# Reciprocal rows of five softmax sums spread over the partitions by DMA instead of by TensorE, with their divisions set later

## The chip, the cores and the metric

The kernel runs on the eight cores of one Trainium2 chip. The batch of 16 is split over the cores, two elements to each, and the cores don't talk to each other. The metric is the time of the slowest core, in microseconds (us). Engines: PE is TensorE, DVE is VectorE, ACT is ScalarE, POOL is GpSimd, SP is SyncE, which here only issues DMAs.

## What is computed

A graph attention layer with twelve heads, an additive bias, a residual and a layer norm, all in float32:

```python
q, k, v = heads(x @ Wq.T), heads(x @ Wk.T), heads(x @ Wv.T + bv)   # x: (16, 512, 384), heads of 32
a = einsum('bnhd,bmhd->bhnm', q, k) * 384 ** -0.5 + adj[:, None]   # (16, 12, 512, 512)
a = where(all(a == 0, axis=-1)[..., None], -inf, a)
a = nan_to_num(softmax(a, axis=-1))
o = einsum('bhnm,bmhd->bnhd', a, v)
out = layernorm(x + o @ Wo.T + bo)                                 # over the last axis, eps 1e-5
```

## The kernel before

**Tiling.** A core holds two batch elements b. Its twelve heads go in three groups g of four heads a (4 x 32 columns are the 128 partitions), its 512 query rows in four tiles t of 128. One *unit* u is the softmax of one head over one tile: 128 query rows by 512 keys. A group of one element has 16 units (two halves of eight), the core 96.

**One step.** All engines run the same loop over steps s = 0 to 95, each in an order of its own that is written out by hand. On PE, step s makes the scores of unit s + 3 (`scores`, L588), then pieces of the product with V (`weigh_v`, L619, at the steps of the table `PV_AT`), then transposes the exponentials of unit s (`turn_p`, L599), then pieces of projections (the table `CHUNKS`, L491 and others). On DVE, step s takes the bias and row maximum of unit s + 2 (`row_max`, L810), then whatever tables put there: reciprocals of row sums (`RECIP_AT`), the DVE part of a projection that PE finished a step ago (`chunk`), a division (`DIVIDE_AT`), and last, for the units in `VECTOR_UNITS`, the copy of the transposed exponentials out of PSUM (`take_pt`, L949). ACT copies the other units (L765), then takes the exponential of unit s + 2 (L717), then does its own parts of the chunks, and last rounds a divided result (`ROUND_AT`, L756). Nothing overtakes on an engine: who waits on a semaphore holds up all that stands behind.

**The sums.** The products with V of one group of one element are a *sum* i. There are seven: sums 0 to 4 are whole groups of 512 columns, the last group is cut into halves, sums 5 and 6. The product stands transposed in the PSUM bank `o_bank`: 32 dimensions of four heads down the partitions, query rows along the columns. It must be divided by the softmax row sums, which stand the other way, with query rows down the partitions. The way of the reciprocals is this:

1. DVE takes the reciprocals of sum i (`reciprocals`, L886), POOL multiplies in a mask for dead rows (`spread`, L412 to L423) and copies each of the 16 columns 32 times side by side into `recip_heads` (L428).
2. PE transposes `recip_heads` in four 128 x 128 pieces into a PSUM bank (`turn_recip`, L570; the `"r"` chunks, at steps 19, 37, 51, 67, 83 for sums 0 to 4 and 91 for sum 5), so that each head's reciprocals stand on its 32 partitions.
3. ACT copies the bank to `o_cols` (`take_recip`, L746), once the low part of sum i - 1 has been read out of it.
4. DVE multiplies `o_bank` by `o_cols` in place (`divide_o`, L923, or L920 and L921 in two halves for sums 1 and 4). PE's next product, `weigh_v(i + 1, 0)`, waits for that (`o_ready`), since it writes `o_bank` again.
5. ACT rounds the result to its high part (`round_o`, L756), POOL subtracts to get the low part (`low_part`, L434), and the output projection multiplies both.

**POOL's order** is written out too. Its end is `spread(4)`, `normalise(0, 1)`, `normalise(0, 2)`, `low_part(4)`, `spread(5)`, `normalise(0, 3)`, `low_part(5)`.

**SP's order** is one list of DMAs: loads, then `stack(b, g)`, which stacks the parts of keys and queries of a group into `kq_stack` by 12 DMAs (L318), with loads of the next bias rows (`load_adj_half`, L289) and residual (`load_resid`, L304) in between, and eight stores of the output at the end (L325). Its waits stand in this list as well.

Of the kernel before, what the change touches and what calls it, by code (L numbers as in the profile page):

```python
# [51 lines left out]
SLOTS = 4  # L52
KQ_SLOTS = 2
STACK_SLOTS = 2
PT_SLOTS = 3
# [48 lines left out]
RECIP_AT = [15, 30, 46, 62, 79, 88]  # L104
DIVIDE_AT = [23, 39, 56, 71, 85, 93]
ROUND_AT = [23, 39, 56, 76, 85, 94]

# [47 lines left out]
def build(nc, x_t, x, adj, w0, w1, w2, w3, w4, w5, w6, w7, bv, bo, out):  # L155
    weights = (w0, w1, w2, w3, w4, w5, w6, w7)
    with ExitStack() as ctx:
        def sb(name, shape, dt=F32):
            return ctx.enter_context(nc.sbuf_tensor(name, shape, dt))
# [4 lines left out]
        def sem(name):  # L164
            return ctx.enter_context(nc.semaphore(name))
# [23 lines left out]
        recip, recip_live = sb("recip", [P, UNITS_G]), sb("recip_live", [P, UNITS_G])  # L189
        recip_heads = sb("recip_heads", [P, UNITS_G, HD])  # L190
        bn, mv, variance = sb("bn", [P, NT, 6]), sb("mv", [P, NT, 2]), sb("variance", [P, NT, 1])
# [45 lines left out]
        recip_made, recip_ready, last_recip_ready = sem("recip_made"), sem("recip_ready"), sem("last_recip_ready")  # L237
        r_done, r_ready = sem("r_done"), sem("r_ready")
        o_ready, o_hi_ready, o_lo_ready, last_o_hi_ready, last_o_lo_ready = sem("o_ready"), sem("o_hi_ready"), sem("o_lo_ready"), sem("last_o_hi_ready"), sem("last_o_lo_ready")
        proj_done, residual_added, stats_made, mean_made = sem("proj_done"), sem("residual_added"), sem("stats_made"), sem("mean_made")  # L240
        norm_scalars, variance_made = sem("norm_scalars"), sem("variance_made")
        last_rstd, y_ready, resid_ready = sem("last_rstd"), sem("y_ready"), sem("resid_ready")


        sums = [(b, g, (0, 1)) for b in range(B) for g in range(G)]
        sums = sums[:-1] + [(B - 1, G - 1, (0,)), (B - 1, G - 1, (1,))]
# [30 lines left out]
        def _(sp):  # L277
# [28 lines left out]
            def stack(b, g, between=None):  # L306
# [8 lines left out]
                for a in order:  # L315
# [4 lines left out]
                    if between and a == order[1]:  # L320
                        between()

            def store(b, t):
                sp.wait_ge(y_ready, NT * b + t + 1)
                sp.dma_start(out[b, t * P:(t + 1) * P, :], resid[:, b, t, :]).then_inc(stored, 16)  # L325
# [26 lines left out]
            load_resid(0)  # L352
            stack(0, 2)
            stack(1, 0, lambda: load_adj_half(1, 0))
            load_resid(1)
            load_adj_half(1, 1)
            stack(1, 1)
            stack(1, 2)
            for b in range(B):
                for t in range(NT):  # L360
                    store(b, t)
# [4 lines left out]
        def _(pool):  # L366
# [36 lines left out]
            def spread(i):  # L403
# [3 lines left out]
                own, of_all = sum_units(i)  # L407
                done = 6 * i
                pool.wait_ge(lin_read, G * b + g + 1)
# [12 lines left out]
                pool.wait_ge(recip_made, i + 1)  # L422
                nc.gpsimd.tensor_tensor(recip_live[:, own].rearrange("p (h n a) -> p h a n", a=A, n=PER_HALF), heads(recip[:, own]),  # L423
                                        heads(live[:, own]), ALU.mult).then_inc(stats, 1)

                wait(pool, r_done, i)
                pool.wait_ge(stats, done + 6)
                nc.gpsimd.tensor_copy(recip_heads[:, own, :], recip_live[:, own].unsqueeze(2).broadcast_to([P, own.stop - own.start, HD])).then_inc(recip_ready, 1)  # L428

# [47 lines left out]
        def _(pe):  # L477
# [85 lines left out]
            def turn_recip(i, bank):  # L563
                if i == LAST_SUM:
                    pe.wait_ge(last_recip_ready, 1)
                else:
                    pe.wait_ge(recip_ready, i + 1)
                cols = sum_cols(i)
                for t in range(cols.start // P, cols.stop // P):
                    last = pe.transpose(bank[:, t * P:(t + 1) * P], recip_heads[:, t * A:(t + 1) * A, :].rearrange("p a d -> p (a d)"), ident[:, :])  # L570
                last.then_inc(r_done, 1)
# [133 lines left out]
        def _(act):  # L705
# [35 lines left out]
            def take_recip(i, bank):  # L741
                cols = sum_cols(i)
                act.wait_ge(r_done, i + 1)

                wait(act, o_lo_ready, min(i, LAST_SUM - 1))
                nc.scalar.activation(o_cols[:, cols], bank[:, cols], ACT.Copy).then_inc(r_ready, 1)  # L746
# [56 lines left out]
        def _(dve):  # L803
# [97 lines left out]
            def last_spread():  # L901
                own, of_all = sum_units(LAST_SUM)
                dve.wait_ge(last_stats, 3)
                dve.wait_ge(recip_made, LAST_SUM + 1)
                nc.vector.scalar_tensor_tensor(recip_live[:, own].rearrange("p (n a) -> p a n", a=A), live[:, own].rearrange("p (a n) -> p a n", a=A), 1.0,
                                               recip[:, own].rearrange("p (a n) -> p a n", a=A), ALU.add, ALU.mult).then_inc(last_stats, 1)

                dve.wait_ge(r_done, LAST_SUM)
                dve.wait_ge(last_stats, 4)
                nc.vector.tensor_copy(recip_heads[:, own, :], recip_live[:, own].unsqueeze(2).broadcast_to([P, UNITS_H, HD])).then_inc(last_recip_ready, 1)  # L910

            def divide_o(i):
                b, g, halves = sums[i]
                cols = sum_cols(i)
                dve.wait_ge(r_ready, i + 1)
                dve.wait_ge(pv_done, i + 1)
# [119 lines left out]
```

## Time and profile before

| what | value |
|---|---|
| time, median of 3 runs | 165.43 us (165.34 to 165.45) |
| the profiled execution | 165.49 us, span of its slowest core 163.6 us |
| granted TensorE clock, mean by core | 0.990 to 0.999 |
| busy: PE, DVE, ACT, POOL | 155.5, 129.2, 120.0, 51.5 us |

The span runs from the first to the last instruction on the slowest core; the run's own time lies 1.9 us above it. Times in rows are counted from the span's start. A timeline's row gives the start, the duration, the engine, the line, the operation, what is written from what, and the number of instructions merged; brackets give the idle time before and what ended it.

### The profile page before, as it was taken

What the parts mean: (1) busy time and instruction counts of PE and PEld (TensorE: products, weight loads), DVE (VectorE), ACT (ScalarE), POOL (GpSimd) and SP (SyncE); (2) the same over time, 40 slices, a digit from 0 to 9 for tenths busy, and PEclk for the clock granted to TensorE, in tenths of its full rate; (3) what the DMA queues carried; (4) which work ended last, traced back from release to release, by engine and by line L of the source; (5) the groups of instructions that cost most, each with busy time, mean ns of one, the idle gap of its engine ahead of it and who ended that gap; (6) DMA issues with size and microseconds to landing.
All of it is one profiled execution on the core that took longest, in us unless ns stands there. A gap on an engine that the chain in (4) does not pass through costs nothing.

```text
span 163.6 us, 3454 instructions; the slowest of 8 cores (161.9 to 163.6 us)
## 1 busy us (share of the span) xinstructions
PE 155.5 (95%) x1023; PEld 114.2 (70%) x1023; DVE 129.2 (79%) x331; ACT 120.0 (73%) x291; POOL 51.5 (31%) x92
## 2 busy tenths in 40 slices
PE   7899999997999999999999999999999999999960
PEld 2377789885656878567885779984499945867760
DVE  0447489798557999848988889989799997998793
ACT  3457479989969998877986868966779867995200
POOL 2004203103899582000330002940000783641112
PEclk9999999999999999999999999999999999999999
DMA  4797999993299002568549800002950012010022
GB/s 138 218 285 192 256 245 166 273 238 81 54 274 240 14 4 64 128 182 179 160 101 227 193 0 0 4 2 64 201 119 4 0 50 96 4 50 0 4 96 96
DMA packets 10674, 19.23 MB, mean 118 GB/s; under 512 B 1696, under 2 KB 4768, under 8 KB 10656
## 3 DMA queue, kind: packets, MB, share of 16 engines
q1 hardware_dynamic: 10656, 19.01, 46.6%
q8 instruction: 9, 0.15, 0.4%
q14 instruction: 9, 0.07, 0.2%
HBM read 8.00 MB, written 1.57 MB: 58 GB/s over the span
## 4 chain that ended last, share of the span: by engine, by line
PE 85%; ACT 4%; DMA 4%; DVE 2%; issue 2%; SPq 1%; POOLq 0%; POOL 0%; ACTq 0%; DVEq 0%
PE turn_bank L599 27%; PE chunk_bank L491 21%; PE o_bank L619 14%; PE score_bank L588 13%; DMA x_cols<-x_t 4%; PE score_bank L491 3%; PE chunk_bank L570 2%; PE score_bank L582 2%; PE o_bank L491 1%; ACT p_rows L717 1%; PE chunk_bank L545 1%; PE chunk_bank L522 1%; DVE kq_parts L832 1%; PE turn_bank L522 1%; ACT kq_parts L731 1%
## 5 line engine op out<-in xcount | busy, mean ns | idle before, releaser
L717 ACT ACTIVATE p_rows<-p_rows,neg_max 128x512 f32<-128x512 f32 x96 | 68.6, 717 | 8.5 <-DVE neg_max L810 8.0
L810 DVE CUSTOM_DVE_ANT_0 p_rows<-score_bank,adj_rows 128x512 f32<-128x512 f32 x96 | 63.5, 681 | 0.5 <-PE score_bank L588 0.5
L599 PEld LDWEIGHTS turn_bank<-ident,p_rows 128*128 128x128 f32 x384 | 45.7, 140 | 22.5 <-ACT p_rows L717 8.7
L599 PE MATMUL turn_bank<-ident,p_rows 128*128 128x128 f32 x384 | 59.0, 276 | 0.3 <-ACT p_rows L717 0.3
L765 ACT ACTIVATE pt<-turn_bank 128x512 f32<-128x512 f32 x50 | 29.6, 592 | 16.4 <-PE turn_bank L599 15.9
L588 PE MATMUL score_bank<-kq_stack 96*128 96x512 f32 x92 | 40.3, 438 | 0.6 <-DMA kq_stack<-kq_parts 0.6
L949 DVE COPY pt<-turn_bank 128x512 f32<-128x512 f32 x46 | 31.7, 689 | 10.3 <-PE turn_bank L599 9.6
L619 PE MATMUL o_bank<-pt,v_rows 128*32 128x512 f32 (+1 forms) x224 | 24.6, 540 | 0.0
L588 PEld LDWEIGHTS score_bank<-kq_stack 96*128 96x128 f32 x92 | 17.4, 189 | 2.1 <-issue 1.3
L717 ACT ACTIVATION_READ_ACCUMULATOR p_rows<-p_rows,neg_max 128x1 f32 x96 | 18.2, 190 | 0.0
L434 POOL TENSOR_TENSOR ot_lo<-o_cols,ot_hi 128x512 fp32r<-128x512 f32 x3 | 3.9, 1290 | 31.1 <-ACT ot_hi L756 31.1
L491 PE MATMUL chunk_bank<-xt_hi,w_hi 128*128 128x512 f32 x27 | 12.4, 458 | 0.1
L384 POOL TENSOR_TENSOR w_lo<-pt,w_hi 128x384 fp32r<-128x384 f32 (+1 forms) x3 | 4.7, 1558 | 22.3 <-ACT w_hi L709 22.3
L434 POOL TENSOR_TENSOR xt_lo<-o_cols,xt_hi 128x512 fp32r<-128x512 f32 (+1 forms) x3 | 3.3, 1105 | 26.3 <-ACT xt_hi L756 26.3
L619 PEld LDWEIGHTS o_bank<-pt,v_rows 128*32 128x32 f32 x224 | 5.3, 108 | 8.6 <-issue 8.1
L491 PE MATMUL chunk_bank<-w_hi,xt_hi 128*128 128x384 f32 x27 | 10.7, 396 | 0.0
L491 PE MATMUL chunk_bank<-xt_hi,w_lo 128*128 128x512 f32 x27 | 10.7, 395 | 0.0
L491 PE MATMUL chunk_bank<-xt_lo,w_hi 128*128 128x512 f32 x27 | 10.6, 392 | 0.0
L491 PE MATMUL chunk_bank<-w_lo,xt_hi 128*128 128x384 f32 x27 | 9.1, 337 | 0.0
L491 PE MATMUL chunk_bank<-w_hi,xt_lo 128*128 128x384 f32 x27 | 9.1, 337 | 0.0
L810 DVE DVE_READ_ACCUMULATOR2_ANT neg_max<- 128x1 f32 x96 | 8.0, 83 | 0.0
L400 POOL TENSOR_TENSOR resid<-resid,bo_rows 128x1536 f32<-128x1536 f32 x2 | 7.0, 3501 | 0.0
(111 smaller groups left out, 208.6 us busy)
## 6 DMA issues: line engine op xcount, KB each, us to landing
kq_stack<-kq_parts SPq DMA_DIRECT2D x72, 128.0 KB, 3.8
adj_rows<-adj SPq DMA_DIRECT2D x8, 256.0 KB, 6.3
x_cols<-x_t SPq DMA_DIRECT2D x6, 256.0 KB, 8.3
resid<-x SPq DMA_DIRECT2D x2, 768.0 KB, 6.6
out<-resid SPq DMA_DIRECT2D x8, 192.0 KB, 1.9
pt<-w SPq DMA_DIRECT2D x6, 192.0 KB, 6.3
pt<-w SPq DMA_DIRECT2D x1, 576.0 KB, 8.4
resid<-w SPq DMA_DIRECT2D x1, 576.0 KB, 5.4
```

The source lines that it names most:

```text
L384: nc.gpsimd.tensor_tensor(w_lo[:, w, :, cols], w_raw(i), w_hi[:, w, :, cols].bitcast(F32), ALU.subtract).then_inc(w_lo_by_pool, 1)
L400: nc.gpsimd.tensor_tensor(resid[:, b], resid[:, b], bo_rows[:, :].unsqueeze(1).broadcast_to([P, NT, D]), ALU.add).then_inc(resid_ready, 1)
L434: nc.gpsimd.tensor_tensor(lo[:, g, cols], o_cols[:, cols], hi[:, g, cols].bitcast(F32), ALU.subtract).then_inc(o_lo_ready, 1)
L491: last = pe.matmul(dst, left[i][:, t, left_cols], right[j][:, t, right_cols], start=(t == 0 and i == j), stop=(t == G - 1 and i == 1))
L522: return pe.matmul(bank[:, :], weight(w)[part][:, t, 0:P], x_part[:, t, :], start=(t == 0 and part == 0 and x_part is xt_hi), stop=(t == G ...
L588: pe.matmul(bank[:, :], q_stack[:, slot, a, rows], k_stack[:, slot, a, :], start=True, stop=True).then_inc(scores_done, 1)
L599: last = pe.transpose(turn_bank[u % TURN_BANKS][:, m * P:(m + 1) * P], p_rows[:, u % SLOTS, m * P:(m + 1) * P], ident[:, :])
L619: last = pe.matmul(o_bank[a * HD:(a + 1) * HD, sum_cols(i)], v_rows[:, m, head:head + HD], keys, start=(m == 0), stop=(m == NT - 1), tile_ ...
L717: nc.scalar.activation(p_rows[:, u % SLOTS, :], p_rows[:, u % SLOTS, :], ACT.Exp, bias=neg_max[:, u:u + 1], scale=-1.0, accum_out=row_sum[ ...
L765: nc.scalar.activation(pt[:, h % PT_SLOTS, a, :, n2 * P:(n2 + 1) * P], turn_bank[u % TURN_BANKS][:, :].rearrange("p (m n) -> p m n", m=NT) ...
L810: nc.vector.tensor_tensor_reduce(p_rows[:, u % SLOTS, :], score_bank[u % SCORE_BANKS][:, :], adj_rows[:, t, :], -1.0, BIG, ALU.add, ALU.mi ...
L949: nc.vector.tensor_copy(pt[:, h % PT_SLOTS, a, :, n2 * P:(n2 + 1) * P], turn_bank[u % TURN_BANKS][:, :].rearrange("p (m n) -> p m n", m=NT ...
```

## The change

For sums 0 to 4 (`SPREAD_BY_DMA = 5`) the reciprocals take another way. POOL no longer makes 32 copies. PE transposes the 16 columns themselves, in one transpose to 16 rows of 128, ACT copies these 16 rows to `recip_rows`, and SP stores them to DRAM (8 KB) and reads them back by four DMAs, one for each head of the group, each of which writes its head's four rows to 32 partitions of `o_cols` (64 KB). The store must have landed before the reads are issued, and the reads wait for `o_lo_ready` instead of ACT. The division waits until the four reads have landed. Sums 5 and 6 keep the old way, with a `recip_heads` of half the size.

Divisions and roundings of sums 0 to 4 stand later: steps 27, 42, 57, 76, 88 instead of 23, 39, 56, 71 (76 for the rounding), 85. The steps of the transposes and of the products with V, and POOL's order, stay.

```diff
+SPREAD_BY_DMA = 5
-DIVIDE_AT = [23, 39, 56, 71, 85, 93]
-ROUND_AT = [23, 39, 56, 76, 85, 94]
+DIVIDE_AT = [27, 42, 57, 76, 88, 93]
+ROUND_AT = [27, 42, 57, 76, 88, 94]
...
+            def spread(i):
+
+                sp.wait_ge(r_ready, i + 1)
+                sp.dma_start(r_rows[i], recip_rows[:, :]).then_inc(r_stored, 16)
+                sp.wait_ge(r_stored, 16 * (i + 1))
+                wait(sp, o_lo_ready, i)
+                for a in range(A):
+                    of_head = r_rows[i].rearrange("(t a) n -> a t n", a=A)[a:a + 1].broadcast_to([HD, NT, P])
+                    sp.dma_start(o_cols[a * HD:(a + 1) * HD, :].rearrange("p (t n) -> p t n", t=NT), of_head).then_inc(r_landed, 16)
...
             stack(0, 2)
+            spread(0)
             stack(1, 0, lambda: load_adj_half(1, 0))
+            spread(1)
             load_resid(1)
             load_adj_half(1, 1)
             stack(1, 1)
+            spread(2)
             stack(1, 2)
+            spread(3)
+            spread(4)
...
-                nc.gpsimd.tensor_copy(recip_heads[:, own, :], recip_live[:, own].unsqueeze(2).broadcast_to([P, own.stop - own.start, HD])).then_inc(recip_ready, 1)
+                if i < SPREAD_BY_DMA:
+                    last.then_inc(recip_ready, 1)
+                else:
+                    last.then_inc(stats, 1)
+                    pool.wait_ge(stats, done + 6)
+                    nc.gpsimd.tensor_copy(recip_heads[:, :, :], recip_live[:, own].unsqueeze(2).broadcast_to([P, UNITS_H, HD])).then_inc(recip_ready, 1)
...
-                cols = sum_cols(i)
-                for t in range(cols.start // P, cols.stop // P):
-                    last = pe.transpose(bank[:, t * P:(t + 1) * P], recip_heads[:, t * A:(t + 1) * A, :].rearrange("p a d -> p (a d)"), ident[:, :])
+                if i < SPREAD_BY_DMA:
+                    last = pe.transpose(bank[0:UNITS_G, 0:P], recip_live[:, :], ident[:, :])
+                else:
+                    cols = sum_cols(i)
+                    for n, t in enumerate(range(cols.start // P, cols.stop // P)):
+                        last = pe.transpose(bank[:, t * P:(t + 1) * P], recip_heads[:, n * A:(n + 1) * A, :].rearrange("p a d -> p (a d)"), ident[:, :])
...
                 act.wait_ge(r_done, i + 1)
+                if i < SPREAD_BY_DMA:
+                    wait(act, r_stored, 16 * i)
+                    nc.scalar.activation(recip_rows[:, :], bank[0:UNITS_G, 0:P], ACT.Copy).then_inc(r_ready, 1)
+                    return
...
             def divide_o(i):
...
-                dve.wait_ge(r_ready, i + 1)
+                if i < SPREAD_BY_DMA:
+                    dve.wait_ge(r_landed, 16 * A * (i + 1))
+                else:
+                    dve.wait_ge(r_ready, i + 1)
```

On SP the five spreads stand between the stacks. Around the stack of element 1, group 0, SP's order was (`kq_stack` is the stacking, `adj_rows` the bias rows, `resid` the residual):

```order
L318 DMA kq_stack<-kq_parts 32x2x512
L289 DMA adj_rows<-adj 128x512 x2
L318 DMA kq_stack<-kq_parts 32x2x512
L318 DMA kq_stack<-kq_parts 32x1024
L318 DMA kq_stack<-kq_parts 32x2x512 x2
L318 DMA kq_stack<-kq_parts 32x1024
L318 DMA kq_stack<-kq_parts 32x2x512
L304 DMA resid<-x 128x4x384
L289 DMA adj_rows<-adj 128x512 x2
```

and is now, with the lines of the changed kernel (L331 is the store, L336 the four reads):

```order
L323 DMA kq_stack<-kq_parts 32x2x512
L294 DMA adj_rows<-adj 128x512 x2
L323 DMA kq_stack<-kq_parts 32x2x512
L323 DMA kq_stack<-kq_parts 32x1024
L323 DMA kq_stack<-kq_parts 32x2x512 x2
L323 DMA kq_stack<-kq_parts 32x1024
L323 DMA kq_stack<-kq_parts 32x2x512
L331 DMA r_rows<-recip_rows 16x128
L336 DMA o_cols<-r_rows 32x4x128 x4
L309 DMA resid<-x 128x4x384
L294 DMA adj_rows<-adj 128x512 x2
```

The store and the reads of sum 1 stand behind six of the stack's DMAs and two bias loads, and ahead of the residual of element 1.

On DVE the division of sum 4 stood at step 85, ahead of the row maximum of unit 88:

```order
L920 TENSOR_TENSOR o_cols<-o_bank,o_cols 128x256
L921 TENSOR_TENSOR o_cols<-o_bank,o_cols 128x256
L949 COPY pt<-turn_bank 128x4x128
L810 ISA p_rows,neg_max<-score_bank,adj_rows 128x512
L810 ISA neg_max 128x1
L810 ISA p_rows,neg_max<-score_bank,adj_rows 128x512
L810 ISA neg_max 128x1
L810 ISA p_rows,neg_max<-score_bank,adj_rows 128x512
L810 ISA neg_max 128x1
L886 RECIPROCAL recip<-row_sum 128x8
L849 TENSOR_TENSOR resid<-chunk_bank,resid 128x384
```

and stands now at step 88, behind the row maximum of unit 90, the reciprocals of sum 5 and the statistics of an output tile:

```order
L840 ISA p_rows,neg_max<-score_bank,adj_rows 128x512
L840 ISA neg_max 128x1
L916 RECIPROCAL recip<-row_sum 128x8
L879 TENSOR_TENSOR resid<-chunk_bank,resid 128x384
L883 BN_STATS bn<-resid 128x6
L887 BN_AGGR mv<-bn 128x2
L953 TENSOR_TENSOR o_cols<-o_bank,o_cols 128x256
L954 TENSOR_TENSOR o_cols<-o_bank,o_cols 128x256
L840 ISA p_rows,neg_max<-score_bank,adj_rows 128x512
```

The division moved past three row maxima, a copy, a reciprocal and the three statistics of one tile; the row maximum behind it is unit 91's.

## Rows read from the trace of the kernel before

**Rows 1.** The page's chain that ended last, shares of the span by engine.

```profile
PE 85%; ACT 4%; DMA 4%; DVE 2%; issue 2%; SPq 1%; POOLq 0%; POOL 0%; ACTq 0%; DVEq 0%
```

**Rows 2.** Windows: stretch, length, PE, PEld, DVE, ACT, POOL busy (count), clock, DMA.

```profile
45.00:100.00 55.00, 54.92 (x378) 39.87 (x375) 45.34 (x117) 45.13 (x114) 17.85 (x23) 1.00 0.54 131
100.00:151.00 51.00, 51.00 (x369) 37.75 (x368) 46.56 (x122) 41.12 (x102) 20.33 (x42) 1.00 0.19 48
```

**Rows 3.** The chain in order of time: sum 2's four transposes (start, us, what).

```profile
91.89 0.44 PE chunk_bank L570 x4
```

**Rows 4.** Timeline of SP: the stacks (start, us of issuing, count).

```profile
44.10 7.70 SPq L318 DMA_DIRECT2D kq_stack<-kq_parts  x12
...
70.58 4.70 SPq L318 DMA_DIRECT2D kq_stack<-kq_parts  x6
...
83.85 8.65 SPq L318 DMA_DIRECT2D kq_stack<-kq_parts  x12
...
112.04 7.67 SPq L318 DMA_DIRECT2D kq_stack<-kq_parts  x12
```

**Rows 5.** DMA issues, KB each, median us to landing: windows 130:147, 112:121.6, 74.6:75.3.

```profile
out<-resid SPq DMA_DIRECT2D x4, 192.0 KB, 1.9
...
kq_stack<-kq_parts SPq DMA_DIRECT2D x12, 128.0 KB, 2.4
...
kq_stack<-kq_parts SPq DMA_DIRECT2D x2, 128.0 KB, 3.4
```

**Rows 6.** A broadcast read's issue on SP, ns min/median/max, from the view by tile.

```profile
L298 SPq DMA_DIRECT2D bo_rows<-bo x1: 434/434/434, 22.7 to 22.7; - x1
```

**Rows 7.** Timeline, steps 42 to 46, around the new place of sum 1's division.

```profile
79.71 0.69 DVE L832 SCALAR_TENSOR_TENSOR kq_parts<-chunk_bank,kq_parts 128x512 fp32r<-128x512 f32 x1
...
80.32 0.68 DVE L810 CUSTOM_DVE_ANT_0 p_rows<-score_bank,adj_rows 128x512 f32<-128x512 f32 x1
...
81.53 0.68 DVE L810 CUSTOM_DVE_ANT_0 p_rows<-score_bank,adj_rows 128x512 f32<-128x512 f32 x1
...
83.64 0.60 PE L599 MATMUL turn_bank<-ident,p_rows 128*128 128x128 f32 x4
```

**Rows 8.** Timeline: the row maxima before sum 0's, 2's, 3's new divisions; sum 2's copy.

```profile
57.88 0.68 DVE L810 CUSTOM_DVE_ANT_0 p_rows<-score_bank,adj_rows 128x512 f32<-128x512 f32 x1
...
93.30 0.57 ACT L746 ACTIVATE o_cols<-chunk_bank 128x512 f32<-128x512 f32 x1
...
99.81 0.68 DVE L810 CUSTOM_DVE_ANT_0 p_rows<-score_bank,adj_rows 128x512 f32<-128x512 f32 x1
...
125.14 0.69 DVE L810 CUSTOM_DVE_ANT_0 p_rows<-score_bank,adj_rows 128x512 f32<-128x512 f32 x1
```

**Rows 9.** Timeline, steps 83 to 91: sum 4's way, then sum 5's reciprocals.

```profile
137.31 0.59 ACT L746 ACTIVATE o_cols<-chunk_bank 128x512 f32<-128x512 f32 x1
...
138.56 0.42 DVE L920 TENSOR_TENSOR o_cols<-o_bank,o_cols 128x256 f32<-128x256 f32 x1
...
138.90 0.41 DVE L921 TENSOR_TENSOR o_cols<-o_bank,o_cols 128x256 f32<-128x256 f32 x1
...
139.34 0.63 ACT L756 ACTIVATE xt_hi<-o_cols 128x512 fp32r<-128x512 f32 x1
...
140.06 1.29 POOL L434 TENSOR_TENSOR xt_lo<-o_cols,xt_hi 128x512 fp32r<-128x512 f32 x1 [3.12 <-ACT xt_hi L756]
...
141.31 0.20 POOL L412 TENSOR_TENSOR live<-lin,adj_sum 128x8 f32<-128x8 f32 x1
...
143.15 0.71 ACT L717 ACTIVATE p_rows<-p_rows,neg_max 128x512 f32<-128x512 f32 x1
143.17 0.18 DVE L857 BATCH_NORM_AGGREGATE mv<-bn 128x2 f32<-128x6 f32 x1
143.24 0.40 POOL L428 COPY recip_heads<-recip_live 128x256 f32<-128x256 f32 x1
...
145.92 0.38 PE L570 MATMUL chunk_bank<-ident,recip_heads 128*128 128x128 f32 x2
```

More of the change, by code:

```diff
@@ L189, in build @@
         recip, recip_live = sb("recip", [P, UNITS_G]), sb("recip_live", [P, UNITS_G])
-        recip_heads = sb("recip_heads", [P, UNITS_G, HD])
+        recip_heads = sb("recip_heads", [P, UNITS_H, HD])
+        recip_rows = sb("recip_rows", [UNITS_G, P])
         bn, mv, variance = sb("bn", [P, NT, 6]), sb("mv", [P, NT, 2]), sb("variance", [P, NT, 1])
@@ L238, in build @@
         r_done, r_ready = sem("r_done"), sem("r_ready")
+        r_stored, r_landed = sem("r_stored"), sem("r_landed")
         o_ready, o_hi_ready, o_lo_ready, last_o_hi_ready, last_o_lo_ready = sem("o_ready"), sem("o_hi_ready"), sem("o_lo_ready"), sem("last_o_hi_ready"), sem("last_o_lo_ready")
@@ L242, in build @@
         last_rstd, y_ready, resid_ready = sem("last_rstd"), sem("y_ready"), sem("resid_ready")
+        r_rows = nc.dram_tensor("r_rows", [SPREAD_BY_DMA, UNITS_G, P], F32).ap()
         sums = [(b, g, (0, 1)) for b in range(B) for g in range(G)]
@@ L407, in spread @@
                 own, of_all = sum_units(i)
-                done = 6 * i
+                done = 5 * i
                 pool.wait_ge(lin_read, G * b + g + 1)
@@ L422, in spread @@
                 pool.wait_ge(recip_made, i + 1)
-                nc.gpsimd.tensor_tensor(recip_live[:, own].rearrange("p (h n a) -> p h a n", a=A, n=PER_HALF), heads(recip[:, own]),
-                                        heads(live[:, own]), ALU.mult).then_inc(stats, 1)
                 wait(pool, r_done, i)
-                pool.wait_ge(stats, done + 6)
-                nc.gpsimd.tensor_copy(recip_heads[:, own, :], recip_live[:, own].unsqueeze(2).broadcast_to([P, own.stop - own.start, HD])).then_inc(recip_ready, 1)
+                last = nc.gpsimd.tensor_tensor(recip_live[:, own].rearrange("p (h n a) -> p h a n", a=A, n=PER_HALF), heads(recip[:, own]),
+                                               heads(live[:, own]), ALU.mult)
+                if i < SPREAD_BY_DMA:
[4 more added lines that the diff above has]
+                    nc.gpsimd.tensor_copy(recip_heads[:, :, :], recip_live[:, own].unsqueeze(2).broadcast_to([P, UNITS_H, HD])).then_inc(recip_ready, 1)
             def low_part(i):
@@ L909, in last_spread @@
                 dve.wait_ge(last_stats, 4)
-                nc.vector.tensor_copy(recip_heads[:, own, :], recip_live[:, own].unsqueeze(2).broadcast_to([P, UNITS_H, HD])).then_inc(last_recip_ready, 1)
+                nc.vector.tensor_copy(recip_heads[:, :, :], recip_live[:, own].unsqueeze(2).broadcast_to([P, UNITS_H, HD])).then_inc(last_recip_ready, 1)
             def divide_o(i):
```

## The prediction

> **What bounds the kernel now.** I read the chain that ended last first: 85% of the span is PE [rows 1]. Next I asked whether PE merely looks busy there: in the stretches 45 to 100 and 100 to 151 us it was busy 54.92 of 55 and all of 51 us, at a granted clock of 1.00, while DVE had 45 and 47 us of work [rows 2]. So PE sets the pace, DVE follows with little room, and two things change the time: work taken from PE, and any wait that reaches it. The third view is therefore SP's timeline and the landings of its DMAs, the fourth the order of DVE, ACT and POOL at the five new divisions. Sums are made against the profiled execution (165.49 us, span 163.6), which lies 0.06 above the median of the three runs, so the same sum holds for the median.
>
> **What is removed.** Four transposes of a sum take 0.44 us of the chain [rows 3]; sums 0, 1, 3 and 4 read alike, between 0.44 and 0.52. One instead of four saves 3 x 0.11 = 0.33 us, five times **1.65 us**, all on PE and so all on the path. ACT's copy of 0.59 us [rows 9] gets shorter and POOL's 32-fold copy goes; neither engine ends the waits here, so I count them at nothing.
>
> **What the new way costs in time.** Nothing in the trace stores 8 KB or broadcasts from DRAM on an idle queue, so I bound it. A landing takes 1.9 us (output stores, alone) to 2.4 us (stack DMAs of 128 KB, alone) [rows 5]. The four reads follow each other on SP by 0.47 us (a broadcast's issue of 0.43 and the gap to the next) to 0.64 us (12 stack DMAs in 7.67 us) [rows 4, 6]. From the store's issue to the last landing that makes 1.9 + 3 x 0.47 + 1.9 = 5.2 us at least, 2.4 + 3 x 0.64 + 2.4 = 6.7 us at most. I take 5.9: the store resembles the output stores, and the reads are many small rows like the stack's. Behind a running stack the landing is up to 1.0 us later (3.4 against 2.4) [rows 5].
>
> The Trainium skill (DMA: Bandwidth & Descriptors, Latency and other measured facts) puts the floor of a tiny transfer's round trip to DRAM at about 0.8 us, well under the 1.9 us of the output stores. By it both hops would be about 1 us shorter and the chain would take some 3 to 4 us. No row here has so small a transfer; what it would do is the second rival.
>
> **The five divisions.** I compare when the data lands with when DVE comes to the division, by the times of before; what an earlier sum gains or loses shifts both sides of a later one alike.
> - Sum 0: SP issues the stack until 51.8 [rows 4], then the chain, up to 1.0 later for the stack ahead of it: 57.0 to 59.5, in the middle 58.2. DVE is there at 57.88 + 0.68 = 58.56, less the 0.33 that PE has saved by then [rows 8]. Cost 0 to 1.3; I take 0.1.
> - Sum 1: SP is free at 75.28 [rows 4], less 0.3, since what it waited for came from PE. With 5.2 to 6.7 and 0.2 to 0.6 for the stack in flight the reads land between 80.4 and 82.3, by my value 81.1. DVE comes to it behind the low part of a query chunk, 79.71 + 0.69 = 80.4 [rows 7], less 0.66 for the two sums' transposes = 79.7. The division takes 0.75 (two halves, 138.56 to 139.31) [rows 9] and so ends at D = 81.15 to 83.05, by my value 81.85. Queued behind it on DVE are row maximum 45, a copy and row maximum 46, 1.9 us from 80.32 to 82.21 [rows 7], and then ACT's exponential of unit 46, 0.9 with its accumulator and hand-offs, so PE can turn unit 46 at D + 2.85. It did at 83.64 [rows 7] and would at 82.98 now, without the wait. The cost is D - 80.13: 1.0 to 2.9, **I take 1.7**.
> - Sum 2: SP and ACT's copy are done by 93.9 [rows 4, 8]; landed 99.1 to 100.6. DVE is there at 99.81 + 0.68 = 100.49 [rows 8]. Nothing.
> - Sum 3: the way back waits on SP behind 12 stack DMAs, until 119.7 [rows 4]; landed 124.9 to 126.4. DVE is there at 125.83 [rows 8]. The old place of the division, 6 us earlier, is free, so DVE may be 0.6 early. Cost 0 to 0.6; I take 0.1.
> - Sum 4: ACT's copy is over by 137.9 [rows 9]; landed 143.1 to 144.6, by my value 143.8. DVE comes to the division behind the statistics, at 143.17 + 0.18 = 143.35 [rows 9]. It ends between 144.1 and 145.35, by my value 144.55.
>
> **Where sum 4's lateness goes.** This is the larger term, and it hardly hangs on the DMA. `low_part(4)` stands ahead of `spread(5)` on POOL, and that order isn't changed. Before, the rounding ran at 139.34, the low part from 140.06 to 141.35, and sum 5's seven POOL instructions from 141.31 to 143.64, 2.3 us before PE's transposes of sum 5 at 145.92 asked for them [rows 9]. That slack is all there is. Now the rounding starts when the division ends (ACT's exponential at 143.15 is over by 143.95) and takes 0.63, the low part 1.29 and a hand-off of 0.1, the seven instructions 2.33 [rows 9]: 144.55 + 4.4 = 148.95. PE waits with its transposes until then, **3.0 us** later than 145.92. With the data landed in time it is 144.1 + 4.4 = 148.5, 2.6 us; at the late end 149.75, 3.8 us. PE's wait for `o_ready` at step 89 lies within this. Behind the wait are the scores and transposes of the last four units; PE was busy all the time there [rows 2], so it cannot make up for it, and I take off only 0.1 for what the others have ready by then.
>
> **Moved loads.** The residual of element 1 is issued some 5 us later, behind sum 1's reads; it, the next bias rows and the next stack are used tens of microseconds later: nothing. The output stores of element 0 stand behind sum 4's reads; nobody waits for them.
>
> **Sum:** -1.65 + 0.1 + 1.7 + 0 + 0.1 + 2.9 = +3.15 us, 165.49 + 3.15 = 168.6. All low ends give -1.65 + 1.0 + 2.5 = +1.85 (167.3), all high ends -1.65 + 1.3 + 2.9 + 0.6 + 3.7 = +6.85 (172.3).
>
> **Rivals.**
> 1. *Faster.* The waits stay off the path: the reads find DVE late anyway, and PE's wait before sum 5's transposes is covered, because PE comes there late or what is left behind it is bound by another engine. Then the gain stands, less at most 0.35 at sum 1: 163.8 to 164.2. It decides at one point, whether POOL's 4.4 us behind the division fit ahead of PE's step 91. For it: POOL is the least busy engine. Against it: from 143.35, the earliest for the division, to 145.92 there are 2.6 us, and 0.75 + 4.4 are needed. 0.06.
> 2. *Short landings.* An 8 KB store and 64 KB reads land about 1 us sooner each than the smallest rows here, 3.2 us for the chain at the low end. Then sum 1 costs 0.3 (the division is crowded in at 79.7, D = 80.45), sums 0 and 3 nothing, sum 4 still 2.5: -1.65 + 0.3 + 2.5 = +1.15, 166.6. Chance 0.18: both hops would have to beat every row of [rows 5].
>    By the floor that the Trainium skill gives (DMA: Bandwidth & Descriptors, Latency and other measured facts) it would be this one.
> 3. *Long landings.* The reads fetch each row 32 times in pieces of 512 bytes, and the trace has nothing of the kind; if each hop takes 1.5 us more than my value, each chain is 3 us longer: sum 0 costs 2.9, sum 1 4.7, sums 2 and 3 2.4 each and sum 4 6.0, together -1.65 + 18.4 = +16.7, 182. DMA engines idle for most of 100 to 151 us (share 0.19) [rows 2] speak against it. 0.05.
> 4. *No change.* Half of sum 5's wait is made up and sum 1 is covered: within 0.33 us. 0.05. That the change doesn't do what it says is excluded by the order on SP, DVE and PE.
>
> **How the numbers follow.** The forecast has the remaining 0.66. A measurement of this kernel can tell about 0.2%, 0.33 us, from no change. Faster is the first rival, 0.06, same the fourth, 0.05, slower the rest, 0.89. The range takes in the second rival and most of the forecast's own bounds, 166.3 to 171.0, and leaves out the first, third and fourth and a sliver of the forecast, under 0.2.
>
> **What would show it.** In the profile after: one transpose for each of sums 0 to 4, 0.11 us of the chain; the five chains from store to last landing near 5.9 us; DVE waiting for the DMA at sum 1's division by 1 to 2 us and hardly at sums 0, 2 and 3; and PE waiting for POOL's `recip_heads` ahead of sum 5's transposes, by more than 1 us, with `low_part(4)` just ahead on POOL. If the last wait is absent, the largest term is wrong; if DVE doesn't wait at sum 1, the landings are.

## The result and the profile after

The changed kernel takes **174.02 us** (median; 173.41 to 174.89) where the kernel before takes 165.64: a ratio of **1.049 [1.044, 1.055]**, +8.4 us against a forecast of +3.15 and outside its range. (Here and below, ratios leave out runs in which a whole die was slowed and runs over 1.5% above the fastest of their kernel, ranges only the former.) The profiled execution is 173.8 us. The sum had been made on core 0's trace, so the spans by core come first:

```profile
core 0: 166.7 us, clock 0.993
core 1: 169.6 us, clock 0.994
core 2: 168.8 us, clock 0.994
core 3: 171.9 us, clock 0.982
core 4: 168.5 us, clock 0.992
core 5: 170.5 us, clock 0.991
core 6: 167.8 us, clock 0.993
core 7: 170.5 us, clock 0.983
```

Core 0 came out 3.1 us longer, as the sum said, though 0.4 us of that agreement is chance: its start came 0.41 us earlier, and from step 18 on it lost 3.5. But the eight lay within 1.7 us of each other before and lie 5.2 us apart now, and in each of the five runs another core is the slowest. Over these runs the mean span of a core is 163.4 us before (46 runs taken beside the experiments) and 169.4 after (5 runs), the slowest core's 164.3 and 172.2. So a core loses about 6.0 us on average, and the slowest another 1.9.

The page's chain by engine, on core 3; PE held 85% [rows 1]:

```profile
PE 44%; DMA 12%; issue 12%; SPq 10%; ACT 9%; DVE 7%; POOL 3%; POOLq 0%; DVEq 0%; ACTq 0%
```

The two stretches of [rows 2], on core 3 (same columns). PE was busy 54.92 and 51.00 us there and now stands still for 3.3 and 2.5 us; DVE did not become the bound:

```profile
45.00:100.00 55.00, 51.69 (x336) 35.46 (x332) 41.07 (x105) 40.89 (x105) 16.00 (x21) 0.97 0.58 142
100.00:151.00 51.00, 48.54 (x339) 36.26 (x335) 44.45 (x117) 39.27 (x97) 14.19 (x28) 1.00 0.25 60
```

What core 3 waited for (us in total, times, longest):

```profile
DVE o_cols L953 <- DMA o_cols<-r_rows: 4.5, 2, 3.4
...
PE o_bank L645 <- DVE o_cols L954: 2.5, 1, 2.5
PE score_bank L614 <- DVE neg_max L840: 2.4, 1, 2.4
...
PE chunk_bank L596 <- POOL recip_heads L451: 1.0, 1, 1.0
```

All three places that the prediction named are there: DVE waits for the reads (L953 is the division of sums 1 and 4), PE for sum 4's division (`o_bank`) and for sum 5's reciprocals (`recip_heads`). Core 0 has the same rows, with 1.7, 1.9, 0.2 and 0.9 us.

One transpose stands where four took 0.44 us [rows 3], and on an idle queue (core 0, sum 4's stretch; KB each, median us to landing) the read lands about as late as an output store, the 8 KB store sooner [rows 5]:

```profile
71.23 0.28 PE L592 MATMUL chunk_bank<-ident,recip_live 128*16 128x128 f32 x1
```

```profile
out<-resid SPq DMA_DIRECT2D x3, 192.0 KB, 2.1
o_cols<-r_rows SPq DMA_DIRECT2D x4, 64.0 KB, 2.1
r_rows<-recip_rows SPq DMA_DIRECT2D x1, 8.0 KB, 1.3
```

(The row's 0.28 us is one transpose from start to end; the next PE instruction starts 0.04 us after its start.)

To put each stage in numbers I take, on every core, the moment at which PE turns a given unit, after minus before on the same core. The differences between such marks give what a stage added (on the slowest core, 3, and on average; the forecast has one value for all):

```
stage (between the turns of units)         forecast  core 0  mean of 8  core 3
before the change acts (start to 18)          -       -0.41     +1.05    +0.88
sums 0, 1: transposes, sum 0's wait (18-42) -0.56     -0.32     -0.15    -0.34
sum 1's wait (42-50)                        +1.70     +1.52     +2.26    +5.34
sums 2, 3: transposes, sum 2 (50-76)        -0.66     -0.50     -0.49    -0.51
sum 3's wait (76-82)                        +0.10     +0.08     +0.64    +0.18
sum 4's transposes (82-88)                  -0.33     -0.34     -0.33    -0.34
sum 4's division, sum 5's wait (88-95)      +2.90     +3.07     +3.22    +3.68
```

Core 3's big stage is sum 1, 3.6 us over the forecast. Its timeline there (start, us, what; in brackets the idle time before):

```profile
82.40 0.40 PE L514 MATMUL chunk_bank<-xt_hi,w_lo 128*128 128x512 f32 x1
83.74 0.42 DVE L953 TENSOR_TENSOR o_cols<-o_bank,o_cols 128x256 f32<-128x256 f32 x1 [3.45 <-DMA o_cols<-r_rows]
...
85.16 0.50 PE L614 MATMUL score_bank<-kq_stack 96*128 96x512 f32 x1 [2.37 <-DVE neg_max L840]
```

DVE stood 3.45 us before the division, the row maximum behind it was late, and PE stood 2.37 us. It cost once more after that. Windows of 1 us on core 3 (the third number from the end is the granted clock):

```profile
86.00:87.00 1.00, 0.89 (x5) 0.58 (x5) 1.00 (x6) 1.00 (x3) 0.91 (x3) 1.00 0.04 13
87.00:88.00 1.00, 0.78 (x5) 0.78 (x5) 1.00 (x3) 0.87 (x4) 0.77 (x4) 0.69 0.08 4
88.00:89.00 1.00, 1.00 (x6) 1.00 (x5) 0.93 (x5) 0.74 (x2) 0.24 (x2) 0.50 0.87 188
89.00:90.00 1.00, 1.00 (x5) 0.80 (x4) 0.00 (x0) 1.00 (x3) 0.00 (x0) 0.50 0.98 369
90.00:91.00 1.00, 1.00 (x6) 0.86 (x5) 0.50 (x1) 0.26 (x2) 0.00 (x0) 0.61 0.91 229
```

After the stand PE ran at 1.2 instead of 2.4 GHz for 3.4 us, from 87.4 us on. By the marks 3.68 us were lost up to the turn of unit 46 at 87.22, just ahead of the clock's fall, and 1.66 behind it.

### The profile page after: what moved, and what is told of

Read it like the earlier page. It is cut to its first block, busy times and chain, and to the rows that moved or that the text cites. A ratio compares the mean times of both kernels' runs of the same rounds, so it can differ in the third digit from the quotient of the medians.

```text
span 171.9 us, 3443 instructions; the slowest of 8 cores (166.7 to 171.9 us)
## 1 busy us (share of the span) xinstructions
PE 155.9 (91%) x1008; PEld 113.4 (66%) x1008; DVE 129.2 (75%) x331; ACT 118.8 (69%) x291; POOL 48.3 (28%) x87
## 4 chain that ended last, share of the span: by engine, by line
PE 44%; DMA 12%; issue 12%; SPq 10%; ACT 9%; DVE 7%; POOL 3%; POOLq 0%; DVEq 0%; ACTq 0%
PE turn_bank L625 14%; PE chunk_bank L514 11%; SPq L323 8%; PE score_bank L614 6%; PE o_bank L645 6%; DMA kq_stack<-kq_parts 4%; DMA o_cols<-r_rows 4%; ACT p_rows L743 4%; PE score_bank L514 3%; DVE p_rows L840 3%; DMA r_rows<-recip_rows 2%; DMA x_cols<-x_t 2%; ACT pt L795 2%; PE chunk_bank L545 2%; SPq L336 1%
## 5 line engine op out<-in xcount | busy, mean ns | idle before, releaser
L625 PE MATMUL turn_bank<-ident,p_rows 128*128 128x128 f32 x384 | 60.1, 279 | 1.8 <-ACT p_rows L743 1.7
L857 DVE TENSOR_TENSOR kq_parts<-chunk_bank,kq_parts 128x512 fp32r<-128x512 f32 x6 | 4.1, 690 | 4.2 <-ACT kq_parts L757 4.0
```

The lines of the kernel that those rows point to most:

```text
L625: last = pe.transpose(turn_bank[u % TURN_BANKS][:, m * P:(m + 1) * P], p_rows[:, u % SLOTS, m * P:(m + 1) * P], ident[:, :])
L857: nc.vector.tensor_tensor(kt_lo[:, slot, :], bank[:, :], kt_hi[:, slot, :].bitcast(F32), ALU.subtract).then_inc(kq_lo_ready, 1)
```

## The experiments

Three theories: (1) the terms hold for a core, and the rest is that each core meets its own late landings and the slowest counts; (2) the DMAs and moved loads cost by themselves; (3) the later places cost most of it, whatever carries the rows.

### The places alone

The kernel before with two tables of the change:

```diff
-DIVIDE_AT = [23, 39, 56, 71, 85, 93]
-ROUND_AT = [23, 39, 56, 76, 85, 94]
+DIVIDE_AT = [27, 42, 57, 76, 88, 93]
+ROUND_AT = [27, 42, 57, 76, 88, 94]
```

> The kernel before with nothing changed but the ten places of the divisions and roundings of sums 0 to 4 (the old spreading by PE and ACT stays). Three theories of the +8.4 us. (1) Worst of eight: the terms of the sum hold for one core (core 0 came out 3.5 us longer from step 20 on), and the rest is that every core meets its own late landings and its own start, and the slowest counts. Then this kernel has sum 4's wait of about 2.6 us on every core alike and no scatter by landings: 168.0 us (167.3 to 168.8), spans of the eight cores within 2.5 us of each other. (2) DMA load: the added transfers and the loads moved behind them cost by themselves; this kernel has none, so 168.0 at most. (3) Places: the late divisions themselves cost most of it, whatever carries the rows: 172 us or more.

Measured: 168.82 us, just above what theory 1 said; ratio 1.015 [1.011, 1.019], mean core +2.9; in four runs all spans between 165.6 and 167.3. PE's waits on core 0:

```profile
PE o_bank L619 <- DVE o_cols L921: 1.3, 1, 1.3
...
PE chunk_bank L570 <- POOL recip_heads L428: 1.0, 1, 1.0
```

By the marks every core loses 2.6 us at sum 4 and 0.2 each at sums 0 and 1, where the later division crowds DVE; none scatters. So most of sum 4's term is the place and needs no DMA. The third theory, that the places cost most of it, falls, but they are nearly half: 2.9 of 6.0 us.

### The DMAs alone

The kernel before with SP's order of the change; the source is a tile of zeros, the target a tile that is no longer read:

```diff
+sp.dma_start(r_rows[i], warm[0:UNITS_G, 0:2 * P].bitcast(F32)).then_inc(r_stored, 16)
+sp.wait_ge(r_stored, 16 * (i + 1))
...
+    sp.dma_start(x_cols[a * HD:(a + 1) * HD, 0, :].rearrange("p (t n) -> p t n", t=NT), of_head).then_inc(r_landed, 16)
```

> The kernel before with the old spreading and the old division places, and SP's new DMAs added at their places with their waits (store of 8 KB, four broadcast reads, the loads behind them moved as in the change), but reading a tile of zeros and writing into a tile that is no longer used, so that no engine waits for a landing. Theory 1 (worst of eight): nobody waits, 165.4 to 166.2 us. Theory 2 (DMA load): 169 us or more. Theory 3 (places): 165.4 to 166.2.

Measured: 165.99 us, ratio 1.000 [0.997, 1.003]. Its chains of landings took 4.8 to 8.7 us, as scattered as in the changed kernel, and the marks of all cores stay flat to 0.05 us from step 18 on. Theory 2 falls: the transfers alone cost nothing here, waiting for their landings does.

### The gain alone

The kernel before, with one transpose for four:

```diff
+if i < 5:
+    last = pe.transpose(bank[0:UNITS_G, 0:P], recip_live[:, :], ident[:, :])
+    last.then_inc(r_done, 1)
+    return
```

> The kernel before with one transpose of the 16 columns for sums 0 to 4 and the four left out; ACT still copies the whole bank, so the reciprocals that the division uses are left out and the output is not the layer's. It is the gain alone. The prediction's term is -1.65 us, 163.9 us. The marks in the trace after (PE's turn of the same unit on the same core, before against after) show 0.33 us saved at each sum but about 0.2 handed back within two steps at sums 0, 1 and 2: -1.1 us, 164.4 us.

Measured: 164.42 us, ratio 0.988 [0.984, 0.992]; mean core -1.5 us, by the marks -1.3. Each sum saves 0.31 to 0.37, and at sums 0 and 2 half of it is gone a few steps later. In the changed kernel the net was 1.1 to 1.2 on most cores, with the cost of sum 0's later place in it.

### Sum 4 put back

```diff
-if i < SPREAD_BY_DMA:
+if i in [0, 1, 2, 3]:
...
-DIVIDE_AT = [27, 42, 57, 76, 88, 93]
+DIVIDE_AT = [27, 42, 57, 76, 85, 93]
```

> The changed kernel with sum 4 put back: its four transposes, ACT's copy and its division and rounding at step 85; sums 0 to 3 by DMA at their new places. By the marks sum 4 costs 2.7 to 3.7 us a core, mean 3.2, and its transposes save 0.33: theories 1 and 3 give 174.0 - 2.9 = 171.1 us (170.2 to 172.0), with the spans of the cores still 3 us or more apart. Theory 2 (DMA load) gives 173 us or more, since four fifths of the DMAs stay.

Measured: 171.02 us, as expected, ratio 1.028 [1.024, 1.032]; the spans of one run go from 163.7 to 169.7. Sum 1 cost 1.4 us on core 7 and 5.6 on core 5, whose chain of landings took 9.2. The scatter is there without sum 4, as theory 1 says.

### Sum 5's reciprocals first

```diff
 normalise(0, 2)
-low_part(4)
 spread(5)
+low_part(4)
 normalise(0, 3)
```

> The changed kernel with one exchange on POOL: the reciprocals of sum 5 (its seven instructions) ahead of the low part of sum 4 instead of behind it. Theory of the prediction: PE's wait for POOL ahead of sum 5's transposes (1.13 to 1.15 us on every core) hangs on that order alone and goes; PE's wait at step 89 for sum 4's division (1.6 to 2.5 us) stays: 174.0 - 1.1 = 172.9 us (172.2 to 173.6). Rival: what stands behind is bound by another engine and PE waits as long elsewhere: 174.0 us.

Measured: 173.94 us (171.34 to 174.69), ratio 1.034 [1.018, 1.050]: by the time inconclusive, sum 1's scatter covers it. (Beside this and the next three runs the kernel before took 167.0 us, beside the one with long pieces below 167.8, beside the others 165.6 to 166.3; so across these, ratios compare and times don't.) By the marks it is plain: between units 91 and 92 seven cores lose at most 0.01 where each lost 1.13 or more; the eighth ran at a lowered clock there. PE's wait at step 89, 1.7 to 2.7 us, stayed.

### The residual's load elsewhere

```diff
 spread(1)
-load_resid(1)
 load_adj_half(1, 1)
 stack(1, 1)
 spread(2)
+load_resid(1)
```

> The changed kernel with the residual load of element 1 (768 KB) issued behind sum 2's reads instead of 0.47 us behind sum 1's last read. Theory a: this load holds up sum 1's last reads, which take 2.0 us on some cores and 2.7 to 4.4 on others. Then all of them land within 2.4 us, sum 1 costs 1.7 us at most on every core, no core's clock falls there, and the time is 171.5 us (170.5 to 172.5). Theory b: the late reads come from elsewhere (other cores' transfers in the same memory): the same scatter and 173.3 to 174.7 us.

Measured: 172.25 us (172.18 to 173.41), ratio 1.034 [1.026, 1.041], mean core 168.6. No read of sum 1 took over 2.7 us; in the seven traces in which the load follows the same reads directly, the longest read was over 2.6 us on 31 of 56 cores, up to 4.8. Now sum 2's reads stand ahead of the load, and they took over 2.6 us on four of eight cores, up to 3.8. So the load does hold up the reads issued just ahead of it. It isn't all, and here theory a missed: on cores 1 and 2 the store landed only after some 3.5 us instead of 1.9, sum 1 cost 2.4 and 5.2 us there, and core 2's clock fell. What holds up the stores was not tested; theory b, other cores' transfers, remains.

### One read, and no DRAM

Two runs. The first stores the rows head by head and reads them in one DMA; the second drops the store and reads out of SBUF, one DMA for each query tile:

```diff
+of_head = r_rows[i].rearrange("(a t) n -> a (t n)", a=A).unsqueeze(1).broadcast_to([A, HD, N])
+sp.dma_start(o_cols[:, :], of_head).then_inc(r_landed, 16)
```

```diff
+of_tile = recip_rows[t * A:(t + 1) * A, :].unsqueeze(1).broadcast_to([A, HD, P])
+sp.dma_start(o_cols[:, t * P:(t + 1) * P], of_tile).then_inc(r_landed, 16)
```

> The changed kernel with the rows stored head by head, so that one DMA of 256 KB in pieces of 2 KB reads them back instead of four of 64 KB in pieces of 512 bytes. Theory: the three further issues of 0.47 us are part of the chain, which falls from 5.7 to about 4.4 us; sum 1 then costs 0.3 us and sum 3 nothing on most cores, sum 4 still 2.7: 171.2 us (170.2 to 172.2). Rival: one transfer of 256 KB lands as late as the last of four (over 3.3 us): 173.3 to 174.7 us.

> The changed kernel without DRAM: four DMAs, one for each query tile, copy the 16 rows from their place in SBUF to the 128 partitions, with the broadcast in the source. No store, so the chain is 3 x 0.47 + 2.1 = 3.5 us instead of 5.7. Theory: sums 0 to 3 then have landed when DVE comes, and what stays is the late places with sum 4's tail (3.0 us on a core in the run with the places alone) less the transposes' gain (1.3 us): 167.5 us (166.7 to 168.5), the cores within 2.5 us of each other. Rival: rows read 32 times out of one partition land late, above 4 us each: 170 us or more.

Measured: 179.55 us (ratio 1.078 [1.067, 1.090]) and 196.97 us (1.181 [1.172, 1.190]). Both expectations missed; both came out by their rivals, and slower than these said. In the first run (core 0, issue and division) the read was issued at 77.56 and DVE divided at 85.33, 7.8 us later; in the second, SP needed 5.79 us to issue the four DMAs:

```profile
77.56 0.56 SPq L335 DMA_DIRECT2D o_cols<-r_rows  x1
...
85.33 0.42 DVE L952 TENSOR_TENSOR o_cols<-o_bank,o_cols 128x256 f32<-128x256 f32 x1 [4.59 <-DMA o_cols<-r_rows]
```

```profile
50.53 5.79 SPq L334 DMA_DIRECT2D o_cols<-recip_rows  x4
```

Every transfer ends with some packets of 4 bytes, called end packets here. In the packets of sum 0 (core 0) the single read has 4 of them, and its 128 pieces spread over 3.8 us; the changed kernel's four reads have 64 end packets, 16 each, and 512 pieces in 2.0 us. The second run's DMAs have 4 each as well. The Trainium skill (DMA: Bandwidth & Descriptors, Why a DMA increments its semaphore by 16 and not by 1) lets the slowest dimension decide how many engines carry a transfer; four heads outermost leave four, and the trace agrees.

### Long pieces on all engines

Rows stored head by head again, but four reads:

```diff
+of_head = r_rows[i].rearrange("(a t) n -> a (t n)", a=A)[a:a + 1].broadcast_to([HD, N])
+sp.dma_start(o_cols[a * HD:(a + 1) * HD, :], of_head).then_inc(r_landed, 16)
```

> The changed kernel with the rows stored head by head, as in the run with one read of 256 KB, but read back by four DMAs of 64 KB, one for each head, whose pieces are 2 KB. Theory: that run was slow because one transfer whose source has four heads as its outermost dimension keeps four DMA engines busy where the four transfers of the changed kernel, with 32 partitions outermost, keep sixteen; not because its pieces are 2 KB long. Then each of these four lands about 2 us after its issue, chains are 5.2 to 7.7 us as in the changed kernel, and the time is 173 to 175 us (0.5 us of either side by chance). Rival: long pieces of one source row are slow by themselves: reads of 3 us or more and 177 us or more.

Measured: 173.11 us (171.29 to 174.07), ratio 1.029 [1.012, 1.046]; chains 5.1 to 6.6 us, a read mostly 1.9 to 2.5. So long pieces are not what was slow; the four engines are what is left to explain it. Of the forms tried, four reads with 32 partitions outermost are the quickest.

### Later divisions for sums 1 and 3

The second of two runs also has `spread(5)` ahead of `low_part(4)`:

```diff
-DIVIDE_AT = [27, 42, 57, 76, 88, 93]
+DIVIDE_AT = [27, 45, 57, 78, 88, 93]
```

> The changed kernel with the divisions and roundings of sum 1 at step 45 instead of 42 and of sum 3 at step 78 instead of 76 (PE's next product asks for them at steps 49 and 82). Theory (worst of eight): the scatter of the landings, 5.1 to 9.2 us for a chain, costs only where the division follows too soon; three steps more, about 4 us, cover it at sum 1 and two steps at sum 3. What stays is the transposes' gain (1.1 to 1.3 us), the places (0.2 to 0.4) and sum 4 (2.7 to 3.7): 168.3 us (167.4 to 169.3), and the eight cores within 2.5 us of each other. Rival: the late landings reach PE by another way (the loads queued behind the reads, the stack of the next group) and the time stays at 173 us or more.

> The same, and sum 5's seven instructions ahead of sum 4's low part on POOL. Theory: PE's wait for sum 5's reciprocals (1.13 us on every core) goes and nothing takes its place, now that sum 1's scatter no longer covers the difference: 167.2 us (166.3 to 168.2). Rival: another wait of the same length: 168.3.

Measured: 170.19 us (168.66 to 172.51) and 169.55 (168.68 to 170.83); mean core 166.1 and 165.5. The profiled 168.66 is what was expected: sum 1 costs nothing on five cores and 0.3 to 1.0 on three, sum 3 only the 0.2 of its place; but in other runs one core lies at 168 to 171. In the second trace that is core 1, which lost 4.8 us between units 26 and 38. Sum 0's division meets a late landing there (core 1: timeline, then windows of 2 us, the clock again third from the end):

```profile
59.68 0.69 DVE L956 TENSOR_TENSOR o_cols<-o_bank,o_cols 128x512 f32<-128x512 f32 x1 [1.66 <-DMA o_cols<-r_rows]
```

```profile
60.00:62.00 2.00, 1.60 (x8) 0.81 (x7) 2.00 (x5) 1.42 (x3) 0.89 (x1) 1.00 0.00 0
62.00:64.00 2.00, 1.43 (x9) 0.87 (x9) 2.00 (x7) 1.78 (x5) 2.00 (x2) 1.00 0.00 0
64.00:66.00 2.00, 1.71 (x4) 1.21 (x5) 2.00 (x6) 1.52 (x5) 1.99 (x2) 0.63 0.23 49
66.00:68.00 2.00, 2.00 (x10) 1.95 (x9) 0.96 (x4) 0.82 (x2) 1.20 (x5) 0.50 0.90 202
68.00:70.00 2.00, 2.00 (x9) 1.68 (x8) 1.38 (x6) 0.78 (x2) 0.00 (x0) 0.50 0.65 142
```

DVE waited 1.66 us and then worked without a gap until 66 us to catch up; PE stood three times for 0.3 to 0.6 us meanwhile, and its clock fell at 64.5 for 6.8 us. The marks give 1.4 us before the fall and 3.7 from it on.

### Four sums, and room at each

Sums 0 to 3 by DMA, sum 4 the old way, in two runs. The first also loads the residual behind the next bias rows:

```diff
+DIVIDE_AT = [27, 45, 57, 78, 85, 93]
...
-load_resid(1)
 load_adj_half(1, 1)
+load_resid(1)
```

The second leaves SP's order and moves the two `add_bias` on POOL behind the next reciprocals:

```diff
+DIVIDE_AT = [33, 46, 62, 78, 85, 93]
...
-add_bias(0)
 spread(1)
+add_bias(0)
...
-add_bias(1)
 spread(3)
+add_bias(1)
```

> Sums 0 to 3 by DMA with their divisions at steps 27, 45, 57 and 78, the residual of element 1 loaded behind the next bias rows instead of right behind sum 1's reads, and sum 4 the old way at step 85. Theory: four sums' transposes gain 1.0 us on every core, the places give back 0.2 to 0.4, and no landing is waited for: 0.6 to 0.8 us faster than the kernel before, ratio 0.996 (0.993 to 0.999). Rival: a core still meets a late landing in most runs, or the later places cost as much as the transposes gain: ratio 1.000 or above.

> Sums 0 to 3 by DMA with room for late landings everywhere: divisions and roundings at steps 33, 46, 62 and 78 (PE's next products ask at 36, 49, 66 and 82), SP's order as in the changed kernel, sum 4 the old way at step 85, and on POOL the reciprocals of sums 1 and 3 ahead of the bias of the residual, since the low parts now come later. Theory (worst of eight by late landings, wherever the room is under 4 us): no core waits for a landing at any sum, the transposes' gain of 1.0 us stays less what the places take on DVE: 165.0 us where the kernel before has 165.6, ratio 0.996 (0.992 to 1.000), spans within 2.5 us. Rival: late landings are not what is left in the run with sums 0 to 3 at 27, 45, 57 and 78 (170.0 us); it stays above 168 us.

Measured: the first 170.01 us, ratio 1.022 [1.017, 1.026], its rival; the second 165.87 us, ratio **0.996 [0.994, 0.998]**. In the first run no core waits at sums 1 and 3; the moved load stands ahead of sum 2's store, which landed after 3.7 to 5.4 us instead of 2.0, and seven cores lose 0.7 to 1.9 us for it. Four cores lose 2.0 to 2.2 us at sum 0. In the second run all this goes: landings still took 4.9 to 10.0 us, but six of eight cores lose nothing at any sum, and two lose 1.2 and 0.4 us at sum 1. Against the changed kernel that is a clear gain. Against the kernel before it is at most a small one: the ratio and the mean core of 162.7 (-0.7 us) are of ten runs; in three of the 13 one core came out late, 166.0 to 167.0 us, and the run took 167.8 to 168.9, where 17 runs of the kernel before reach 166.8 at most. Over all runs the means are 166.2 and 166.1 us, so nothing is gained on the metric as it stands. The profiled run is one of the three, and its late core was 4.3 us late before sum 0.

### All five sums with room

The changed kernel with POOL's order of the last run, `spread(5)` ahead of `low_part(4)`, and:

```diff
-DIVIDE_AT = [27, 42, 57, 76, 88, 93]
+DIVIDE_AT = [33, 46, 62, 78, 88, 93]
```

> The changed kernel (all five sums by DMA) with divisions at steps 33, 46, 62, 78 and 88, the same two exchanges on POOL, and sum 5's reciprocals ahead of sum 4's low part. Theory: only sum 4's wait at step 89 is left (1.6 to 2.5 us a core, the division can't stand later), less the gain of 1.3 us: 0.5 to 1.5 us slower than the kernel before, ratio 1.006 (1.002 to 1.012). Rival: late landings at sums 0 to 3 still reach PE: ratio 1.015 or above.

Measured: 168.80 us, ratio 1.017 [1.013, 1.021], more than expected. Sums 0, 2 and 3 cost nothing, sum 1 on one core 0.9. At step 89 the cores lost 1.6 to 3.0 us, with sum 4's last read taking 2.9 to 4.1 us, and four then ran at half the clock, up to 1.5 us more (core 4's clock was 0.59 from 145 to 148 us). Sum 4 has no later place, as PE's next product asks for the division at step 89, so in this order it doesn't pay by DMA.

## Why the prediction was wrong, step by step

- **What bounds the kernel, and the three places:** right. PE sets the pace, and DVE waits at sum 1, PE at step 89 and ahead of sum 5's transposes.
- **What is removed, -1.65:** too large. Alone it is -1.3 to -1.5: DVE follows closely, as the prediction itself said, and 0.35 us of the gain is waited away at once. The later divisions of sums 0 and 1 cost 0.2 us each by crowding DVE, which the working left out.
- **The chain, 5.9 us (5.2 to 6.7):** right in the middle, too narrow at the end. 40 chains have a median of 5.8, 34 lie in the range, the longest is 7.7. So the second rival is out: the 8 KB store took 1.33 us at least and 2.0 in the median. The Trainium skill's floor for a tiny transfer (DMA: Bandwidth & Descriptors, Latency and other measured facts), about 0.8 us, is a bound that no transfer here came near.
- **Sum 1, 1.7 us (1.0 to 2.9): the step that failed.** Its rule holds: on core 0 the reads landed at 80.89, division's end less 80.13 makes 1.51, and 1.52 were lost. But one landing time was used for eight cores, and the slowest counts. The mean was 2.3, inside the range; core 3 lost 5.34, 3.68 ahead of the clock's fall and 1.66 behind it, and the 3.6 us over the forecast are most of the 5.5 by which core 3 missed the whole sum. The clock's fall stood nowhere in the working.
- **Moved loads, nothing:** wrong, and a cause of the former. The residual's load was costed by who needs it, not by what it does to the reads ahead of it on the queue. The output stores behind sum 4's reads were put at nothing in the same way.
- **Sums 0, 2 and 3:** sum 3's 0.1 (0 to 0.6) was 1.5 to 1.6 us on three cores and at most 0.2 on five; sum 0's 0.1 (0 to 1.3) was 1.3 on one core; sum 2 cost nothing.
- **Sum 4, 2.9 us (2.5 to 3.7):** right in size (2.7 to 3.7 on every core) and in the main in cause: 2.6 come without any DMA. But it is two waits in a row, and the larger one, 1.6 to 2.5 us at step 89 for the division itself, stays when POOL's order is changed; only 1.13 goes. The prediction had put it inside POOL's.
- **The sum:** made on the trace of one core, it came near that core: 3.5 us from step 18 on, with no late landing at sum 1. The mean core was further off: some 0.6 us each by the gain, sum 1 and sum 3, 0.3 by sum 4 and 1.0 by the start. The range took the terms' bounds as if a run drew one value for each; a run draws eight and keeps the worst.

What stays open: why the start of a core moves by up to 5 us, and how far that adds to the slowest core. Core 7 was 5.2 us late before the change acts, in the run with sums 0 to 3 and room at each core 3 was 4.3. Both show the two steps of sum 1: PE stood for a DMA of the first stack, and then the clock was at half for 3.4 us. The row of core 7:

```profile
23.67 0.47 PE L614 MATMUL score_bank<-kq_stack 96*128 96x512 f32 x1 [2.05 <-DMA kq_stack<-kq_parts]
```

The kernel before has the same DMAs, and in its trace no core waits over 0.6 us for a stack; why it came later here is not shown.

## What to carry to other kernels

A wait for a DMA on the path of a kernel that runs on several cores is priced by its slowest landing on any of them, not by the median on one: look at all cores' landings, and leave room (here some 4 us, and two of eight cores still waited) between landing and use, or don't put it on the path. Shift the consumer first and look at what that costs alone; here it was nearly half of the loss before any DMA was issued. And count what is queued directly behind a transfer that someone waits for.

## What the runs showed of the hardware

- A 768 KB load issued 0.47 us behind a 64 KB read stretches it. With the load right behind (seven traces), a read of sum 1 took over 2.6 us on 31 of 56 cores; with the load elsewhere (two) on 2 of 16, 2.7 at most. Sum 1's last read on core 3, in the changed kernel and in the one with the load behind sum 2's reads (KB, us to landing):

```profile
o_cols<-r_rows SPq DMA_DIRECT2D x1, 64.0 KB, 3.9
```

```profile
o_cols<-r_rows SPq DMA_DIRECT2D x1, 64.0 KB, 2.1
```

- PE's clock fell to half after a stand of 2.4 us (core 3 above), and after several of 0.3 to 0.6 us as well (core 1 in the run with later divisions). DVE's wait of 3.45 us came to cost 5.3, the one of 1.66 us 4.8 net of a gain. Not every stand does it: core 3 stood 2.46 us at sum 4 as well, and its clock stayed at 1.00.
- Sum 4's last read took 2.9 to 3.8 us on all eight cores, the three before it 2.5 at most. Only the last has a 192 KB output store issued right behind it, as sum 1's last read has the 768 KB load. No run leaves the store out, so this is not tested. On core 0 the two issues were:

```profile
139.29 1.73 SPq L336 DMA_DIRECT2D o_cols<-r_rows  x4
141.06 2.46 SPq L340 DMA_DIRECT2D out<-resid  x3
```

- The late reads of sums 0 and 3 in the changed kernel (five over 2.5 us) have nothing issued right behind them. All ran while a 16 KB packet of the instruction queue was under way for 0.9 to 1.4 us. So did 12 of the 59 reads of these sums that were on time; that the one causes the other was not tested. At sum 3 the reads over 3.5 us fell on cores 2, 4 and 6 here, and on cores 0, 2, 4 and 6 alone in three other traces (sum 4 put back, sum 5's reciprocals first, room at four sums), which the packets don't explain: the odd cores had them too.
